# Stores by turns on two DMA queues, the wait for a free slot at TensorE, and the uneven rows moved from a load of x to the last weights

## The chip, the cores and the metric

The kernel runs on one core of a Trainium2 chip. The metric is the device time in microseconds (us), lower is better; the median of several runs counts.

## The reference, cut to what matters

A batch of 4096 rows has 32 fields of 64 numbers each. For each of the 496 pairs of fields (i, j) with i < j, field i goes through a 64 by 64 matrix of that pair, and the result is multiplied elementwise by field j. All is float32.

```python
_PAIRS = np.array(list(combinations(range(32), 2)), dtype=np.int32)
xi = x[:, IDX_I, :]          # x: (4096, 32, 64)
xj = x[:, IDX_J, :]
out = jnp.einsum('bpd,ped->bpe', xi, W) * xj     # W: (496, 64, 64)
```

The output has 4096 x 496 x 64 numbers, 520 MB; x has 33.6 MB and W 8.1 MB.

## The kernel before, in words

**Layout.** Fields and features lie on the partitions: a slab holds two fields (128 partitions), so there are 16 slabs. The batch is cut into 8 tiles (TILES) of 512 columns (COLS). The host lays out x, W and the output so that each transfer is contiguous in each row; the output is stored in blocks of 128 partitions x 512 columns, each with two pairs. A tile has 248 blocks.

**Steps.** The plan (lines 21 to 33) cuts a tile into 64 steps. A step "four" fills the four banks of one PSUM slot (four blocks), one VectorE instruction on 128 x 2048 numbers multiplies them with slab x_j (L207). The steps "across" (L213) do the same with two slabs; the steps "inner" (L219) make two blocks with two instructions on 64 partitions each. The first 16 steps of a tile read only slabs 0 to 7, which come with load 0; the later 48 need load 1 too. Slabs 0 to 7 are last read in step 47, slabs 8 to 15 in step 63 (load_free, L120).

**TensorE** (L226 to L246) waits for VectorE to have left the PSUM slot (two slots), for the load of x and, in the first tile, for the weights (four loads, W_LOADS, each with a quarter of the pairs in the order of use). Each bank is one matmul call on 64 rows; the trace shows two matmul instructions for each call, so a step has eight. The last of a step raises step_ready.

**VectorE** (L186 to L224) waits for step_ready and, where the step's first block is the first of a store, for the slot in the store ring (L192). The ring has four slots (STORE_SLOTS) of 16 blocks, 4 MB each; a slot is free when the store that last used it has landed. Each step raises step_done. There are 124 stores in all, 15.5 to a tile.

**Queues.** SyncE (SP) issues the four loads of weights (L164) and then every store, in order, each after the step that fills it (L169). At the end it waits for all stores (L171). ScalarE (ACT) issues the 16 loads of x (L179), two in each tile, each as soon as VectorE has done the last step that reads the slabs to be overwritten. ScalarE computes nothing. A store has 128 rows of 32 KB, a load of x 128 rows of 16 KB, a load of weights 128 rows of 15,872 B.

**The load in two parts.** One load of x, that of tile 4 (TILES // 2) and group 0, is issued as two transfers, rows 0 to 67 and rows 68 to 127 (x_load_rows, L150 to L154), and x_count gives the semaphore's value that follows from it.

Of the kernel before, what the change touches and what calls it, by code (L numbers as in the profile page):

```python
# [7 lines left out]
P = 2 * DIM  # L8
PAIRS = FIELDS * (FIELDS - 1) // 2
COLS = 512  # L10
SLABS = FIELDS // 2
LOAD_SLABS = 8
LOADS = SLABS // LOAD_SLABS
# [51 lines left out]
BLOCKS = len(BLOCK_PAIRS)  # L65
# [27 lines left out]
W_LOADS = 4  # L93
W_LOAD_PAIRS = W_PAIRS // W_LOADS
STORE_BLOCKS = 16


def field_interaction_kernel(nc: bass.Bass, x_dram: bass.AP, w_dram: bass.AP, out_dram: bass.AP):
    fp32 = mybir.dt.float32
    ALU = mybir.AluOpType  # L100

    TILES = x_dram.shape[0]
    N_STEPS = len(STEPS)
    BANKS = 4
    PSUM_SLOTS = 2
    STORE_SLOTS = 4
    STORES = out_dram.shape[0]
    assert STORES * STORE_BLOCKS == TILES * BLOCKS

    first_block, n = [], 0  # L110
    for step in STEPS:
        first_block.append(n)
        n += len(block_pairs(step))

    def slabs_read(step):
        if step[0] == "four":
            return {2 * step[1], 2 * step[1] + 1, step[2]}
        return set(range(2 * step[1], 2 * step[1] + 4))

    load_free = [max(o for o, s in enumerate(STEPS) if any(m // LOAD_SLABS == g for m in slabs_read(s)))  # L120
                 for g in range(LOADS)]
    w_load_end = [max((max(w) + 2 - 1) // W_LOAD_PAIRS for w in W_WINDOWS[:o + 1]) for o in range(N_STEPS)]

    def steps_of_blocks(n):

        t, last = divmod(n - 1, BLOCKS)
        return t * N_STEPS + max(o for o in range(N_STEPS) if first_block[o] <= last) + 1

    ctx = ExitStack()
    with ctx:  # L130
        def sem(name):
            return ctx.enter_context(nc.semaphore(name))

        w_t = ctx.enter_context(nc.sbuf_tensor("w_t", [P, W_PAIRS * DIM], fp32))
        x_t = ctx.enter_context(nc.sbuf_tensor("x_t", [P, SLABS, COLS], fp32))
        store_ring = ctx.enter_context(nc.sbuf_tensor("store_ring", [P, STORE_SLOTS * STORE_BLOCKS * COLS], fp32))
        products = ctx.enter_context(nc.psum_tensor("products", [P, PSUM_SLOTS, BANKS * COLS], fp32))

        x_loaded = [sem(f"x_loaded{g}") for g in range(LOADS)]
        w_loaded = [sem(f"w_loaded{c}") for c in range(W_LOADS)]  # L140
        step_ready = sem("step_ready")
        step_done = sem("step_done")
        stored = [sem(f"stored{s}") for s in range(STORE_SLOTS)]

        block = ctx.enter_context(nc.Block())

        def half(h):
            return slice(h * DIM, (h + 1) * DIM)

        def x_load_rows(t, g):  # L150

            if (t, g) != (TILES // 2, 0):
                return [slice(0, P)]
            return [slice(0, 68), slice(68, P)]  # L154

        def x_count(t, g):

            return 16 * sum(len(x_load_rows(u, g)) for u in range(t + 1))

        @block.sync  # L160
        def _(sp):
            for c in range(W_LOADS):
                at = slice(c * W_LOAD_PAIRS * DIM, (c + 1) * W_LOAD_PAIRS * DIM)
                sp.dma_start(w_t[:, at], w_dram[c]).then_inc(w_loaded[c], 16)  # L164
            for s in range(STORES):
                slot = s % STORE_SLOTS
                sp.wait_ge(step_done, steps_of_blocks((s + 1) * STORE_BLOCKS))
                at = slot * STORE_BLOCKS * COLS
                sp.dma_start(out_dram[s], store_ring[:, at:at + STORE_BLOCKS * COLS]).then_inc(stored[slot], 16)  # L169
            for slot in range(STORE_SLOTS):  # L170
                sp.wait_ge(stored[slot], 16 * len(range(slot, STORES, STORE_SLOTS)))  # L171

        @block.scalar
        def _(act):
            def load_x(t, g):
                if t:
                    act.wait_ge(step_done, (t - 1) * N_STEPS + load_free[g] + 1)
                for r in x_load_rows(t, g):
                    act.dma_start(x_t[r, g * LOAD_SLABS:(g + 1) * LOAD_SLABS, :].rearrange("p m b -> p (m b)"),  # L179
                                  x_dram[t, g, r]).then_inc(x_loaded[g], 16)  # L180

            for t in range(TILES):
                for g in range(LOADS):
                    load_x(t, g)

        @block.vector  # L186
        def _(dve):
            def ring(block):

                s, q = divmod(block, STORE_BLOCKS)  # L190
                if q == 0 and s >= STORE_SLOTS:
                    dve.wait_ge(stored[s % STORE_SLOTS], 16 * (s // STORE_SLOTS))  # L192
                return (s % STORE_SLOTS * STORE_BLOCKS + q) * COLS

            for t in range(TILES):
                x_seen = 0
                for o, step in enumerate(STEPS):
                    slot = (t * N_STEPS + o) % PSUM_SLOTS
                    block = t * BLOCKS + first_block[o]
                    while x_seen <= max(slabs_read(step)) // LOAD_SLABS:  # L200
                        dve.wait_ge(x_loaded[x_seen], x_count(t, x_seen))
                        x_seen += 1

                    dve.wait_ge(step_ready, t * N_STEPS + o + 1)
                    at = ring(block)
                    if step[0] == "four":
                        last = nc.vector.tensor_tensor(  # L207
                            store_ring[:, at:at + 4 * COLS].rearrange("p (q b) -> p q b", q=4),
                            products[:, slot, :].rearrange("p (q b) -> p q b", q=4),
                            x_t[:, step[2]:step[2] + 1, :].to_broadcast([P, 4, COLS]), ALU.mult)  # L210
                    elif step[0] == "across":
                        m = 2 * step[1] + 1
                        last = nc.vector.tensor_tensor(  # L213
                            store_ring[:, at:at + 4 * COLS].rearrange("p (n q b) -> p n q b", n=2, q=2),
                            products[:, slot, :].rearrange("p (n q b) -> p n q b", n=2, q=2),
                            x_t[:, m:m + 3:2, :].unsqueeze(2).to_broadcast([P, 2, 2, COLS]), ALU.mult)
                    else:
                        for h, m in enumerate((2 * step[1] + 1, 2 * step[1])):
                            last = nc.vector.tensor_tensor(  # L219
                                store_ring[half(h), at:at + 2 * COLS].rearrange("p (n b) -> p n b", n=2),  # L220
                                products[half(h), slot, 2 * h * COLS:2 * (h + 1) * COLS]
                                .rearrange("p (n b) -> p n b", n=2),
                                x_t[half(h), m:m + 3:2, :], ALU.mult)
                    last.then_inc(step_done, 1)  # L224

        @block.tensor  # L226
        def _(pe):
            for t in range(TILES):
                x_seen = w_seen = 0
                for o, step in enumerate(STEPS):  # L230
                    so_far = t * N_STEPS + o
                    slot = so_far % PSUM_SLOTS
                    if so_far >= PSUM_SLOTS:
                        pe.wait_ge(step_done, so_far - PSUM_SLOTS + 1)
                    while x_seen <= max(sender for _, _, sender, _ in matmuls(step)) // 2 // LOAD_SLABS:
                        pe.wait_ge(x_loaded[x_seen], x_count(t, x_seen))
                        x_seen += 1
                    while t == 0 and w_seen <= w_load_end[o]:
                        pe.wait_ge(w_loaded[w_seen], 16)
                        w_seen += 1  # L240
                    for (bank, h, sender, _), window in zip(matmuls(step), W_WINDOWS[o]):
                        at = window * DIM
                        last = nc.tensor.matmul(products[:, slot, bank * COLS:(bank + 1) * COLS],  # L243
                                                w_t[half(h), at:at + P], x_t[half(h), sender // 2, :],
                                                start=True, stop=True)
                    last.then_inc(step_ready, 1)  # L246
# [33 lines left out]
```

## Time and profile before

| | us |
|---|---|
| median of 3 runs | 1321.04 |
| lowest and highest run | 1320.99, 1321.98 |
| the profiled execution, its own time | 1321.59 |
| its span, first to last instruction | 1319.8 |

| engine | busy us | share of the span |
|---|---|---|
| TensorE, matmuls | 1038.5 | 79% |
| TensorE, weight loads (beside them) | 363.1 | 28% |
| VectorE | 1143.8 | 87% |

How to read it: an engine's share is an average over the whole span, and the DMA engines' share is a mean over sixteen of them. A queue's line in the profile gives its packets, bytes and the time that its packets took as a share of sixteen engines' span. The chain of waits follows the work that ended last back from the end; each of its pieces names the work that the next one waited for. In the windows, a packet's whole duration is counted where it begins, so that the share of a short window may be above 1.

### The profile page before, as it was taken

The numbers are of one execution on the slowest core, as the hardware profiler recorded it, in microseconds if no ns is written. First come the engines' busy times: TensorE is split into PE (matmuls) and PEld (weight loads), VectorE is DVE, ScalarE is ACT, GpSimd is POOL, SyncE is SP. The second block draws the span as 40 slices with busy tenths as digits, with TensorE's granted clock in tenths as the row PEclk, the third lists the DMA queues.
The fourth block names the chain that finished last, engine by engine and source line by source line (L and its number), as shares of the span: only waits on it lengthen the run. The fifth ranks groups of instructions, "written<-read, shape, count | busy, mean of one in ns | idle before, by whom it ended". The sixth has DMA issues, their size and how long they took to land.

```text
span 1319.8 us, 9063 instructions
## 1 busy us (share of the span) xinstructions
PE 1038.5 (79%) x4096; PEld 363.1 (28%) x4096; DVE 1143.8 (87%) x544; POOL 0.2 (0%) x4
## 2 busy tenths in 40 slices
PE   5998878887787787887688878788787887888880
PEld 1333322222222232222222223222232222222230
DVE  4999989998898898989789989889898998899990
POOL 0000000000000000000000000000000000000000
PEclk9999999999999999999899999999999998999995
DMA  9999999999999999999999999999999999999997
GB/s 404 429 428 423 433 427 432 436 426 427 432 431 433 422 432 429 435 433 421 427 433 432 430 427 428 429 433 433 428 423 435 430 435 421 432 433 431 433 433 314
DMA packets 20777, 562.36 MB, mean 426 GB/s; under 512 B 2307, under 2 KB 2307, under 8 KB 2307
## 3 DMA queue, kind: packets, MB, share of 16 engines
q1 hardware_dynamic: 18432, 528.23, 93.4%
q10 hardware_dynamic: 2307, 33.56, 6.0%
q8 instruction: 32, 0.52, 0.1%
q14 instruction: 6, 0.05, 0.0%
HBM read 41.68 MB, written 520.09 MB: 426 GB/s over the span
## 4 chain that ended last, share of the span: by engine, by line
DMA 65%; DVE 30%; PE 3%; issue 0%; DVEq 0%
DMA out_laid<-store_ring 64%; DVE store_ring L207 26%; PE products L243 3%; DVE store_ring L219 2%; DVE store_ring L213 2%; DMA x_t<-in_x 1%; DVEq L130 0%; DVEq L192 0%
## 5 line engine op out<-in xcount | busy, mean ns | idle before, releaser
L243 PE MATMUL products<-x_t,w_t 64*128 64x512 f32 x4096 | 1038.5, 628 | 248.6 <-DVE store_ring L207 205.2
L207 DVE TENSOR_TENSOR store_ring<-products,x_t 128x2048 f32<-128x2048 f32 x448 | 995.5, 2282 | 121.1 <-DMA out_laid<-store_ring 104.3
L243 PEld LDWEIGHTS products<-x_t,w_t 64*128 64x128 f32 x4096 | 363.1, 190 | 923.2 <-DVE store_ring L207 569.8
L213 DVE TENSOR_TENSOR store_ring<-products,x_t 128x2048 f32<-128x2048 f32 x32 | 73.2, 2289 | 21.0 <-PE products L243 19.7
L219 DVE TENSOR_TENSOR store_ring<-products,x_t 64x1024 f32<-64x1024 f32 x64 | 78.1, 1220 | 3.5 <-DMA out_laid<-store_ring 2.6
L267 POOL MEMSET const-uint8-127<- 128x1 uint8 x1 | 0.1, 103 | 0.0
L267 POOL MEMSET const-bfloat16-1.0<- 128x1 bf16 x1 | 0.1, 102 | 0.0
L267 POOL MEMSET const-float32-0.0<- 128x1 f32 x1 | 0.1, 99 | 0.2 <-issue 0.2
L267 POOL MEMSET const-float32-1.0<- 128x1 f32 x1 | 0.1, 99 | 0.0
## 6 DMA issues: line engine op xcount, KB each, us to landing
out_laid<-store_ring SPq DMA_DIRECT2D x124, 4096.0 KB, 30.4
x_t<-in_x ACTq DMA_DIRECT2D x15, 2048.0 KB, 20.0
w_t<-in_w SPq DMA_DIRECT2D x4, 1984.0 KB, 24.9
x_t<-in_x ACTq DMA_DIRECT2D x1, 1088.0 KB
x_t<-in_x ACTq DMA_DIRECT2D x1, 960.0 KB
```

The source lines that it names most:

```text
L207: last = nc.vector.tensor_tensor(store_ring[:, at:at + 4 * COLS].rearrange("p (q b) -> p q b", q=4), products[:, slot, :].rearrange("p (q ...
L213: last = nc.vector.tensor_tensor(store_ring[:, at:at + 4 * COLS].rearrange("p (n q b) -> p n q b", n=2, q=2), products[:, slot, :].rearran ...
L219: last = nc.vector.tensor_tensor(store_ring[half(h), at:at + 2 * COLS].rearrange("p (n b) -> p n b", n=2), products[half(h), slot, 2 * h * ...
L243: last = nc.tensor.matmul(products[:, slot, bank * COLS:(bank + 1) * COLS], w_t[half(h), at:at + P], x_t[half(h), sender // 2, :], start=T ...
L267: nc = _bacc.Bacc("TRN2", target_bir_lowering=False, num_devices=1, dynamic_dma_scratch_size=1024)
```

## The change

Four things are changed. Stores with an even number stay on SyncE's queue, and those with an odd number are issued on ScalarE's. ScalarE issues the loads of x between them, in the order in which their slabs come free and its stores are filled. VectorE no longer waits for a slot of the store ring: TensorE does, ahead of the matmul for bank 3 in the step whose first block is a store's first. The load of x for tile 4, group 0, is one transfer again, and the last load of weights (number 3) is issued as rows 0 to 67 and rows 68 to 127.

```diff
-        def x_load_rows(t, g):
-            if (t, g) != (TILES // 2, 0):
-                return [slice(0, P)]
-            return [slice(0, 68), slice(68, P)]
-        def x_count(t, g):
-            return 16 * sum(len(x_load_rows(u, g)) for u in range(t + 1))
+        def w_load_rows(c):
+            return [slice(0, 68), slice(68, P)] if c == W_LOADS - 1 else [slice(0, P)]
+        def store(queue, s):
+            slot = s % STORE_SLOTS
+            at = slot * STORE_BLOCKS * COLS
+            queue.dma_start(out_dram[s], store_ring[:, at:at + STORE_BLOCKS * COLS]).then_inc(stored[slot], 16)
 
         @block.sync
         def _(sp):
             for c in range(W_LOADS):
                 at = slice(c * W_LOAD_PAIRS * DIM, (c + 1) * W_LOAD_PAIRS * DIM)
-                sp.dma_start(w_t[:, at], w_dram[c]).then_inc(w_loaded[c], 16)
-            for s in range(STORES):
-                slot = s % STORE_SLOTS
+                for r in w_load_rows(c):
+                    sp.dma_start(w_t[r, at], w_dram[c, r]).then_inc(w_loaded[c], 16)
+            for s in range(0, STORES, 2):
                 sp.wait_ge(step_done, steps_of_blocks((s + 1) * STORE_BLOCKS))
-                at = slot * STORE_BLOCKS * COLS
-                sp.dma_start(out_dram[s], store_ring[:, at:at + STORE_BLOCKS * COLS]).then_inc(stored[slot], 16)
+                store(sp, s)
...
         @block.scalar
         def _(act):
             def load_x(t, g):
-                if t:
-                    act.wait_ge(step_done, (t - 1) * N_STEPS + load_free[g] + 1)
-                for r in x_load_rows(t, g):
-                    act.dma_start(x_t[r, g * LOAD_SLABS:(g + 1) * LOAD_SLABS, :].rearrange("p m b -> p (m b)"),
-                                  x_dram[t, g, r]).then_inc(x_loaded[g], 16)
-
-            for t in range(TILES):
-                for g in range(LOADS):
+                act.dma_start(x_t[:, g * LOAD_SLABS:(g + 1) * LOAD_SLABS, :].rearrange("p m b -> p (m b)"),
+                              x_dram[t, g]).then_inc(x_loaded[g], 16)
+
+            for g in range(LOADS):
+                load_x(0, g)
+            reloads = [((t - 1) * N_STEPS + load_free[g] + 1, t, g) for t in range(1, TILES) for g in range(LOADS)]
+            for s in range(1, STORES, 2):
+                filled = steps_of_blocks((s + 1) * STORE_BLOCKS)
+                while reloads and reloads[0][0] <= filled:
+                    free, t, g = reloads.pop(0)
+                    act.wait_ge(step_done, free)
                     load_x(t, g)
+                act.wait_ge(step_done, filled)
+                store(act, s)
 
         @block.vector
         def _(dve):
-            def ring(block):
-                s, q = divmod(block, STORE_BLOCKS)
-                if q == 0 and s >= STORE_SLOTS:
-                    dve.wait_ge(stored[s % STORE_SLOTS], 16 * (s // STORE_SLOTS))
-                return (s % STORE_SLOTS * STORE_BLOCKS + q) * COLS
-
...
-                    at = ring(block)
+                    at = block % (STORE_SLOTS * STORE_BLOCKS) * COLS
...
                     while t == 0 and w_seen <= w_load_end[o]:
-                        pe.wait_ge(w_loaded[w_seen], 16)
+                        pe.wait_ge(w_loaded[w_seen], 16 * len(w_load_rows(w_seen)))
                         w_seen += 1
                     for (bank, h, sender, _), window in zip(matmuls(step), W_WINDOWS[o]):
                         at = window * DIM
+                        if bank == 3:
+                            s, q = divmod(t * BLOCKS + first_block[o], STORE_BLOCKS)
+                            if q == 0 and s >= STORE_SLOTS:
+                                pe.wait_ge(stored[s % STORE_SLOTS], 16 * (s // STORE_SLOTS))
                         last = nc.tensor.matmul(products[:, slot, bank * COLS:(bank + 1) * COLS],
```

## Rows read from the trace of the kernel before

**Rows 1.** The page: span, and the two queues' packets, MB, share of 16 engines

```profile
span 1319.8 us, 9063 instructions
...
q1 hardware_dynamic: 18432, 528.23, 93.4%
...
q10 hardware_dynamic: 2307, 33.56, 6.0%
```

**Rows 2.** Waits of the whole span: us in total, times, longest us

```profile
DVE store_ring L207 <- DMA out_laid<-store_ring: 104.3, 82, 5.3
...
PE products L243 <- DMA x_t<-in_x: 16.0, 2, 14.5
```

**Rows 3.** The page: DMA issues, KB each, median us to landing

```profile
out_laid<-store_ring SPq DMA_DIRECT2D x124, 4096.0 KB, 30.4
...
x_t<-in_x ACTq DMA_DIRECT2D x15, 2048.0 KB, 20.0
```

**Rows 4.** Chain of waits: start us, us, what; moments after a store's landing

```profile
416.32 0.03 issue
...
543.90 0.03 issue
...
583.30 0.03 issue
...
675.88 0.03 issue
...
724.29 0.03 issue
...
763.01 0.03 issue
...
1241.35 0.03 issue
...
1280.45 0.03 issue
```

**Rows 5.** Windows of the tail: engines' busy us (instructions), PEclk, DMA share, GB/s

```profile
1304.00:1306.00 2.00, 0.00 (x0) 0.00 (x0) 0.00 (x0) 0.00 (x0) 0.50 0.84 360
...
1312.00:1314.00 2.00, 0.00 (x0) 0.00 (x0) 0.00 (x0) 0.00 (x0) 0.50 0.34 147
...
1316.00:1318.00 2.00, 0.00 (x0) 0.00 (x0) 0.00 (x0) 0.00 (x0) 0.50 0.15 66
```

**Rows 6.** DMA queues in windows 280:300, 605:635, 640:655: packets, MB, share

```profile
q10 hardware_dynamic: 144, 2.10, 24.5%
...
q10 hardware_dynamic: 114, 1.69, 13.4%
...
q10 hardware_dynamic: 25, 0.31, 4.9%
```

**Rows 7.** Timeline of ACT from 600 to 660, of PE from 635 to 655

```profile
605.41 45.65 ACTq L179 DMA_DIRECT2D x_t<-in_x  x3
...
649.87 3.70 PE L243 MATMUL products<-x_t,w_t 64*128 64x512 f32 x16 [1.55 <-DMA x_t<-in_x]
```

**Rows 8.** Windows and timeline of SP at the start; landing of the weights (L164)

```profile
29.00:31.00 2.00, 1.79 (x10) 0.69 (x8) 2.00 (x2) 0.00 (x0) 1.00 0.93 397
...
31.00:31.50 0.50, 0.50 (x4) 0.19 (x2) 0.50 (x1) 0.00 (x0) 1.00 2.29 981
...
0.73 1.98 SPq L164 DMA_DIRECT2D w_t<-in_w  x4
...
30.21 9.13 SPq L169 DMA_DIRECT2D out_laid<-store_ring  x2
...
DMA to landing us min/median/max: 13.5/24.9/31.3
```

**Rows 9.** Timeline of VectorE and TensorE: one refill, one step

```profile
336.03 8.88 DVE L207 TENSOR_TENSOR store_ring<-products,x_t 128x2048 f32<-128x2048 f32 x4 [1.74 <-DMA out_laid<-store_ring]
...
617.01 1.99 PE L243 MATMUL products<-x_t,w_t 64*128 64x512 f32 x8 [0.21 <-DVE store_ring L207]
```

More of the change, by code:

```diff
@@ L200, in _ @@
                     while x_seen <= max(slabs_read(step)) // LOAD_SLABS:
-                        dve.wait_ge(x_loaded[x_seen], x_count(t, x_seen))
+                        dve.wait_ge(x_loaded[x_seen], 16 * (t + 1))
                         x_seen += 1
                     dve.wait_ge(step_ready, t * N_STEPS + o + 1)
-                    at = ring(block)
+                    at = block % (STORE_SLOTS * STORE_BLOCKS) * COLS
                     if step[0] == "four":
@@ L235, in _ @@
                     while x_seen <= max(sender for _, _, sender, _ in matmuls(step)) // 2 // LOAD_SLABS:
-                        pe.wait_ge(x_loaded[x_seen], x_count(t, x_seen))
+                        pe.wait_ge(x_loaded[x_seen], 16 * (t + 1))
                         x_seen += 1
                     while t == 0 and w_seen <= w_load_end[o]:
-                        pe.wait_ge(w_loaded[w_seen], 16)
+                        pe.wait_ge(w_loaded[w_seen], 16 * len(w_load_rows(w_seen)))
                         w_seen += 1
```

## The prediction

> **What bounds the kernel now.** I read the page first. The DMA row stands at 9 in every slice but the last, TensorE and VectorE do not, and the two queues' packets take 93.4% and 6.0% of sixteen engines' span: 99.4% together [rows 1]. So nothing that only makes work ready earlier can pay; what pays is less time in packets on whichever DMA engine ends last. The waits say the same: VectorE stands 104.3 us for a free slot of the store ring, while TensorE stands 16.0 us for x, 14.5 of it at the start [rows 2]. A store lands 30.4 us after its issue [rows 3], three stores deep, so a DMA engine has some 20 us of stores queued when a slot comes free.
>
> Next I ask whether the sixteen engines end together. The windows of the tail say no: a share of 0.84 in 1304 to 1306, 0.34 at 1312 to 1314, 0.15 at 1316 to 1318 [rows 5], so five or six engines work at 1313 and about two at 1317. Everything is 99% busy, yet the last two engines set the end.
>
> Then I use the chain of waits as a clock of the last engine. Each link is "slot released, VectorE fills it, store lands", and its start is the moment at which the slowest engine finished a store [rows 4]. One link is four stores. Before the load of x with t = 4: 583.30 - 543.90 = 39.40 us, 9.85 a store. After it: 763.01 - 724.29 = 38.72, 9.68 a store. In the last link: 1280.45 - 1241.35 = 39.10, between the two. My reading: one engine is slow by 0.17 us in each store and was last before t = 4; at t = 4 engines of ordinary pace fell behind it; near the end it has caught up with them and is last, or as good as last, again.
>
> What happened at t = 4 is the load in 68 and 60 rows. An ordinary load is over within its window: 144 packets of the ACT queue in 280 to 300, and a median of 20.0 us to landing [rows 3, 6]. The split one was issued at 605.41 [rows 7], and 25 of its packets still come in 640 to 655; PE got it at 649.87 [rows 6, 7]. So its rows are not spread evenly. Over twelve stores and two loads of x the last engine needs 543.90 - 416.32 = 127.58 us before and 675.88 - 543.90 = 131.98 across the split [rows 4]: it cost the last engine of that time 4.4 us. A row of 32 KB takes 38.72 / 32 = 1.21 us, one of 16 KB 0.605. An engine that alternates x and store rows does one x row in 1.82 us; from 608 to 649 that is some 22 rows instead of 8. With about four such engines at 21 rows, 44 of 128 are left for twelve, 3.7 each: the others were relieved of about 4 rows, 2.4 us, and the slow engine with them (bounds: 0 and 8 rows, 0 and 4.9 us). The Trainium skill, DMA: Bandwidth & Descriptors, section "Why a DMA increments its semaphore by 16 and not by 1", has the number of engines as the largest one up to 16 that divides the rows: 4 for 68 (17 rows each), 15 for 60 (4 each). By that the heavy ones have 21 rows, eleven have 4 and one none, and my sum would be the same unless the slow one is the one with none. The trace agrees as far as it shows it, by the 25 late packets [rows 6].
>
> **The change, part by part.**
>
> *x of t = 4 in one piece.* Four engines lose 13 rows of 0.605 = 7.9 us of work; the slow one gets back its 4 rows, +2.4 us. PE's 1.6 us for this load goes [rows 2, 7]; nothing followed from it, the stores' backlog covered it.
>
> *Last weights in 68 and 60 rows.* 15,872 bytes a row, 0.586 us. The same four engines get 13 rows, 7.6 us, 0.3 less than before. The others are relieved of 4 rows, but to no use. The first store is issued at 30.21, while the weights are still moving (share 0.93 in 29 to 31), and the queue turns over to it at 31.0 to 31.5, when a share of 2.29 marks the start of sixteen store packets at once; the last weights land at most 31.3 us after an issue that came by 2.7, so no later than 34 [rows 8]. Relieved engines would be through at about 31.2 - 2.3 = 28.9 and find nothing until the first store arrives at about 31.1. So they idle some 2 us and start it when they do now. What is kept is the difference from 31.1 to their usual turn: 0 to 1, taken as 0.2. SP's fifth weight issue takes 0.5 us (1.98 for four, [rows 8]), 27 us ahead of the first store: nothing. PE needs these weights only in the last quarter of tile 0, past 100 us: a landing at 39 to 45 is covered.
>
> *Slot wait at TensorE.* It takes the place of VectorE's. Behind it stand the last quarter of this step's 1.99 us and all of the next step; VectorE waits for it through step_ready. A refill becomes 8.88 + 0.5 = 9.4 us [rows 9], under the 9.68 that the DMA needs for a store. Cover: 20 us of queued stores. Without that cover, 120 waits of 0.5 us would cost 60. Nothing else changes: the next step's products take 1.99 beside VectorE's 8.88 / 4 = 2.2.
>
> *Stores by turns.* 62 issues move from SP to ACT, which has only 16 loads to issue otherwise; at 0.5 us each they are 31 us on an idle sequencer. A load of x now stands behind ACT's stores: at worst one store at half rate (19.4 us), then its own 16 rows' turns (about 10 to 15), so 30 to 35 instead of 20.0 [rows 3]. It is wanted after sixteen steps, about four stores or 40 us later, so nothing is late; if it were, each of 14 loads would cost what it is over. The bytes of an engine are the same on either queue. Not shown before: two queues that both carry stores. Bounds: a gain of 0.6% (8 us) at most from idle time, at 99.4% busy [rows 1], and a loss of 31 us, worked out in the first rival. Nearest row: the start, where both queues are full of loads; the last weights land by 34 at the latest [rows 8], and 4 x 4.69 + 2 x 4.84 = 28.4 us of bytes leave 5 us for the way to the first packet and everything else, over 48 alternating rows an engine. Taken: 0.
>
> **Sum**, against the profiled 1321.59 (span 1319.8 and 1.8 around it): the slow engine +2.4 - 0.2 = +2.2; the four heavy ones, now last or 0.5 behind it, -0.3. The later rules: 1321.59 + 2.2 = 1323.8, and the median of the runs stands 0.55 below the profiled one: **1323.2 us**. This kernel's measurement tells about 0.2%, 2.6 us, from no change, so this counts as the same.
>
> **Rivals.**
>
> *Opening a second queue costs (slower).* The packets of an engine take 0.994 x 1319.8 = 1311.9 us [rows 1], while by the paces above its bytes are worth 124 x 9.68 + 16 x 4.84 + 4 x 4.69 = 1296.6. Of the 15.3 us between, up to 1.1 may go to each of the 14 loads of x that join running stores on the other queue; I take 0.5. If an ACT store that finds its queue empty costs the same, 62 of them cost 31 us on engines that run ahead, and those have at most some 14 us of lead to lose (from 1305 to 1319 in the tail, [rows 5]). The two stores of a pair also end nearly together, so a leading engine has one pair, 19.4 us, against 9.4 + 1 for the refill; a lead over 9 us runs it dry, now 18. It decides from the point where an ordinary engine has lost its whole lead and becomes the last. 31 - 14 = 17 us over at the full price, 62 x 1.1 - 14 = 54 at the far end, a few at a small one; I take 10, for 1331. Against: a last engine always has stores on both queues. Chance 0.2.
>
> *The slow engine is the one without a row (slower).* Then it gives back 4.9: 1325.7. Chance 0.08.
>
> *Loads of x come cheaper (faster).* If a load's extra time comes from opening an idle queue, a queue full of stores spares it: 14 x 0.5 = 7 us off the ordinary engines, and if the slow engine's 0.17 a store goes with SP's single queue, up to 21 off it; what ends last is then near 1314 to 1317. For: the slowness is tied to nothing that I see in the rows. Against: before t = 4 the slow engine shows no extra for loads. The Trainium skill, same page, section "Issuing engines are not separate DMA queues", has all queues on the same sixteen engines, so by it stores by turns bring nothing: 1323.2 stands by it, and 99.4% [rows 1] agrees. Chance 0.2.
>
> *Uneven weights do as well as uneven x* (the first store finds the relieved engines busy): -0.2 to +0.5, 1321.2. Chance 0.07.
>
> **Chances.** The forecast holds 0.45; with the rival that repeats the old time, same is 0.52. Slower 0.28, faster 0.20. The forecast's own range is 1321 to 1326; for 8 in 10 it reaches down to 1316 and up to 1331, the first rival's typical value, and leaves out the far ends of both.
>
> **What would show it.** The DMA share in 29 to 31 falls to about 0.3 to 0.5. The last engine of the early stores is 7 us later. 1.6 us of PE's wait for x at 650 is gone, and so is the step of 4.4 us. VectorE's waits for stores become PE's, of the same order of 100 us. x lands in 25 to 35 us. Links of the chain run at 39.4, the slow engine's pace, late in the run, and the tail shows one engine alone for 2 to 3 us. Wrong: any window in mid-run with a share under 0.97 that the last engine shares; links of 40 us or more without a load; links of 38.7 to the end.

## The result and the profile after

The changed kernel takes 1337.81 us, the median of 4 runs from 1335.3 to 1340.79; the kernel before takes 1321.32 (4 runs). The ratio is 1.0124, 95% interval 1.0112 to 1.0136: slower by 1.2%. The profiled execution took 1335.3 us, at the fast end of its four.

The page of the changed kernel: span, the chain's shares, the queues, the DMA issues with their median time to landing.

```profile
span 1333.2 us, 8946 instructions
...
q10 hardware_dynamic: 11232, 293.61, 51.7%
q1 hardware_dynamic: 9507, 268.18, 47.3%
...
DVE 61%; DMA 31%; PE 6%; issue 0%; DVEq 0%; ACTq 0%
...
out_laid<-store_ring SPq DMA_DIRECT2D x62, 4096.0 KB, 24.6
out_laid<-store_ring ACTq DMA_DIRECT2D x62, 4096.0 KB, 25.5
x_t<-in_x ACTq DMA_DIRECT2D x16, 2048.0 KB, 33.0
```

Beside [rows 1, 3]: packets fill 99.0% of sixteen engines' span, against 99.4%. In microseconds that is 0.990 x 1333.2 = 1319.9 in packets and 13.3 idle, against 0.994 x 1319.8 = 1311.9 and 7.9. So the span's 13.4 more us are about 8.0 in longer packets for the same bytes and 5.4 idle (a rounding of 0.1% is 1.3 us). Of the 7.9 before, nearly all lay in the tail [rows 5]; what lies there now is told below, and it is less, so the new idle time lies before the tail. The chain has turned too, from 65% DMA and 30% VectorE to 61% VectorE and 31% DMA. This is a row to distrust: the kernel with TensorE's wait alone (below) has 49% VectorE and 34% DMA at the old time, so moving the wait turns the chain without moving the end.

The waits of the changed kernel (total us, times, longest):

```profile
PEld products L244 <- DMA out_laid<-store_ring: 116.5, 21, 17.6
PE products L244 <- DMA out_laid<-store_ring: 102.1, 11, 16.7
...
PE products L244 <- DMA x_t<-in_x: 28.3, 4, 14.0
```

[rows 2] has 104.3 us in 82 waits of at most 5.3 us, but at VectorE. The kernel before with the wait moved to TensorE, and nothing else changed, is the fair comparison:

```profile
PEld products L245 <- DMA out_laid<-store_ring: 101.3, 93, 5.6
PE products L245 <- DMA out_laid<-store_ring: 39.0, 23, 4.8
```

At the weight loads (PEld), which stand ahead of the matmuls, the total has hardly moved, 101.3 and 116.5 us. But it was in 93 waits of at most 5.6 us, and it is now in 21 of up to 17.6. That is the row to look at. An even trickle of slots has become bursts: no slot for 17 us, then two at once.

How a burst comes about shows between 300 and 350 us. The timeline of the changed kernel, ACT's and SP's queue and TensorE (the brackets hold the idle time before, and what ended it):

```profile
295.89 0.35 ACTq L174 DMA_DIRECT2D x_t<-in_x  x1
305.26 17.92 ACTq L157 DMA_DIRECT2D out_laid<-store_ring  x2
...
314.05 57.11 SPq L157 DMA_DIRECT2D out_laid<-store_ring  x3
...
348.17 4.31 PE L244 MATMUL products<-x_t,w_t 64*128 64x512 f32 x10 [16.73 <-DMA out_laid<-store_ring]
```

And the issues of the windows 300 to 309 and 309 to 317, with the time to landing:

```profile
out_laid<-store_ring ACTq DMA_DIRECT2D x1, 4096.0 KB, 42.9
...
out_laid<-store_ring SPq DMA_DIRECT2D x1, 4096.0 KB, 24.4
```

A load of x goes into ACT's queue at 295.9, and ACT's store at 305.3 stands behind it. That store lands at 305.26 + 42.9 = 348.2. SP's next store is issued 8.8 us later and lands at 314.05 + 24.4 = 338.5, so the younger one overtakes the older by 9.7 us. The ring is refilled in order: TensorE needs the older one's slot next and stands for 16.73 us until 348.17, when that store has landed. By their landings, 16 of the 124 stores of the changed kernel land after a younger one; before, none does. What such a wait costs the DMA engines shows a little later, when the stores that were queued have run out:

```profile
355.00:360.00 5.00, 4.10 (x18) 1.51 (x20) 4.92 (x5) 0.00 (x0) 1.00 0.93 400
360.00:365.00 5.00, 4.58 (x20) 1.74 (x22) 5.00 (x3) 0.00 (x0) 1.00 0.91 387
```

That is 5 x (0.07 + 0.09) = 0.8 us of every engine's time, after a wait of 16.7: the queued stores still cover most of it.

The first idle time has another place. Windows at the start and the end, and TensorE's first slot wait:

```profile
29.00:31.00 2.00, 1.79 (x10) 0.67 (x8) 2.00 (x2) 0.00 (x0) 1.00 0.64 143
...
68.00:72.00 4.00, 3.33 (x16) 1.60 (x16) 3.51 (x3) 0.00 (x0) 1.00 0.55 238
72.00:76.00 4.00, 3.58 (x18) 1.22 (x16) 4.00 (x3) 0.00 (x0) 1.00 0.27 115
1312.00:1316.00 4.00, 0.00 (x0) 0.00 (x0) 0.26 (x1) 0.00 (x0) 0.72 0.95 410
1328.00:1330.00 2.00, 0.00 (x0) 0.00 (x0) 0.00 (x0) 0.00 (x0) 0.50 0.76 328
1330.00:1332.00 2.00, 0.00 (x0) 0.00 (x0) 0.00 (x0) 0.00 (x0) 0.50 0.08 33
```
```profile
63.77 6.58 PE L244 MATMUL products<-x_t,w_t 64*128 64x512 f32 x18 [7.33 <-DMA out_laid<-store_ring]
```

The same two windows of the kernel before:

```profile
68.00:72.00 4.00, 3.62 (x16) 1.07 (x12) 4.00 (x3) 0.00 (x0) 1.00 0.95 410
72.00:76.00 4.00, 3.75 (x16) 1.38 (x16) 4.00 (x2) 0.00 (x0) 1.00 0.94 401
```

From 68 to 72 nearly half of the engines stand idle, and from 72 to 76 nearly three quarters. The tail has lost its slope: 0.95 at 1312 to 1316 and still 0.76 at 1328 to 1330, some 2 us before the last packets, where [rows 5] fall over some 14 us. The engines now end nearly together: ordinary ones have spent their lead on idle time and longer packets.

### The profile page after: what moved, and what is told of

Same layout as the page of the kernel before. It is cut to its first block, busy times and chain, and to the rows that moved or that the text cites. A ratio compares the mean times of both kernels' runs of the same rounds, so it can differ in the third digit from the quotient of the medians.

```text
span 1333.2 us, 8946 instructions
## 1 busy us (share of the span) xinstructions
PE 1061.3 (80%) x4096; PEld 379.5 (28%) x4096; DVE 1136.9 (85%) x544; POOL 0.2 (0%) x4
## 4 chain that ended last, share of the span: by engine, by line
DVE 61%; DMA 31%; PE 6%; issue 0%; DVEq 0%; ACTq 0%
DVE store_ring L203 53%; DMA out_laid<-store_ring 30%; PE products L244 6%; DVE store_ring L215 4%; DVE store_ring L209 3%; DMA x_t<-in_x 1%; DVEq L130 0%; ACTq L174 0%; DVEq L200 0%
## 5 line engine op out<-in xcount | busy, mean ns | idle before, releaser
L244 PE MATMUL products<-x_t,w_t 64*128 64x512 f32 x4096 | 1061.3, 631 | 248.6 <-DMA out_laid<-store_ring 102.1
L244 PEld LDWEIGHTS products<-x_t,w_t 64*128 64x128 f32 x4096 | 379.5, 191 | 929.5 <-DVE store_ring L203 448.7
```

## The experiments

Each ratio is against the kernel before, run on the same chip (medians 1321.4 to 1321.7), with its 95% interval. "No split" means that no transfer anywhere is issued in 68 and 60 rows.

### Each part by itself

**Stores by turns only**, VectorE's wait and the split load of x as before:

```diff
-            for s in range(STORES):
+            for s in range(0, STORES, 2):
                 sp.wait_ge(step_done, steps_of_blocks((s + 1) * STORE_BLOCKS))
+                store(sp, s)
...
+            for s in range(1, STORES, 2):
+                filled = steps_of_blocks((s + 1) * STORE_BLOCKS)
+                while reloads and reloads[0][0] <= filled:
+                    free, t, g = reloads.pop(0)
+                    act.wait_ge(step_done, free)
+                    load_x(t, g)
+                act.wait_ge(step_done, filled)
+                store(act, s)
...
```

> The kernel before with one part of the change alone: stores by turns on SyncE's and ScalarE's queue, loads of x between ScalarE's. Theory A (a load of x in ScalarE's queue makes the next store there land late, the slots of the ring come free out of order, the refill stands, and the DMA engines run out of stores, so that an engine's lead over the slowest one is lost): most of the 16 us, 1330 to 1336, with single slot waits of over 10 us after loads of x. Theory B (the uneven weights at the start do it, by making the first four stores land late): 1321 to 1325. Theory C (an opening cost for each store on a second queue): 1330 or more too, but spread over all stores, with packets longer than 1.21 us and without slot waits over 10 us.

Measured: 1335.01 us, ratio 1.0102 (1.0088 to 1.0117), +13.4 us. Its longest waits for a slot are nearly as long as the changed kernel's, and they stand at VectorE, so they compare with [rows 2]:

```profile
DVE store_ring L216 <- DMA out_laid<-store_ring: 60.0, 18, 15.4
DVE store_ring L222 <- DMA out_laid<-store_ring: 36.1, 4, 16.4
```

14 stores are overtaken. This part alone is most of the loss. It has a second wait too: TensorE stands 18.2 us for the load of x in two parts, until 668.3, and the DMA share falls to 0.46 at 680 to 685. So in this kernel a late load of x drains the engines as well.

**Slot wait at TensorE only:**

```diff
-                if q == 0 and s >= STORE_SLOTS:
-                    dve.wait_ge(stored[s % STORE_SLOTS], 16 * (s // STORE_SLOTS))
...
+                        if bank == 3:
+                            s, q = divmod(t * BLOCKS + first_block[o], STORE_BLOCKS)
+                            if q == 0 and s >= STORE_SLOTS:
+                                pe.wait_ge(stored[s % STORE_SLOTS], 16 * (s // STORE_SLOTS))
```

> The kernel before with only the slot wait moved to TensorE ahead of bank 3. Theories A, B and C: 1321.0 to 1322, since a refill of 9.4 us stays under the 9.68 us that the DMA needs for a store, and two to three stores are queued. Theory D (the wait at TensorE lengthens each refill by more than I count, and this is what drains the queue): 1325 or more.

Measured: 1321.38 us, 0.9997 (0.9988 to 1.0006). It costs nothing.

**The uneven rows moved only**, on one queue of stores:

```diff
-            if (t, g) != (TILES // 2, 0):
-                return [slice(0, P)]
-            return [slice(0, 68), slice(68, P)]
+            return [slice(0, P)]
...
-                sp.dma_start(w_t[:, at], w_dram[c]).then_inc(w_loaded[c], 16)
+                for r in ([slice(0, 68), slice(68, P)] if c == W_LOADS - 1 else [slice(0, P)]):
+                    sp.dma_start(w_t[r, at], w_dram[c, r]).then_inc(w_loaded[c], 16)
...
-                        pe.wait_ge(w_loaded[w_seen], 16)
+                        pe.wait_ge(w_loaded[w_seen], 32 if w_seen == W_LOADS - 1 else 16)
```

> The kernel before with only the uneven rows moved from the load of x for tile 4 to the last weights. Theory A: plus 2.2 us, 1323.5, as predicted for the slow engine that gets its 4 rows of relief at a time when it has nothing to do; VectorE waits some 5 us for the first slot. Theory B: 1333 to 1338. If the relief were kept: 1321.

**No split at all**, the first hunk above alone:

> The kernel before with no transfer in 68 and 60 rows at all. By my count the slow engine has its 4 rows of 0.605 us back, plus 2.4 us: 1323.7, the same as with the split at the weights. If the slow engine is the one that got no row: plus 4.9, 1326. If the split never mattered: 1321.

Measured: 1323.82 and 1323.74 us, both 1.0016 (1.0007 to 1.0025), +2.2 and +2.1. Uneven weights do as well as no uneven rows at all, and the uneven load of x in tile 4 was worth 2.1 us. The tail with no split, 1316 to 1318 and 1318 to 1320, and then the same with uneven weights:

```profile
1316.00:1318.00 2.00, 0.00 (x0) 0.00 (x0) 0.00 (x0) 0.00 (x0) 0.50 0.08 33
1318.00:1320.00 2.00, 0.00 (x0) 0.00 (x0) 0.00 (x0) 0.00 (x0) 0.50 0.08 33
```
```profile
1316.00:1318.00 2.00, 0.00 (x0) 0.00 (x0) 0.00 (x0) 0.00 (x0) 0.50 0.27 115
1318.00:1320.00 2.00, 0.00 (x0) 0.00 (x0) 0.00 (x0) 0.00 (x0) 0.50 0.19 82
```

A share of 0.08 is one or two engines of sixteen, at 33 GB/s; all sixteen move 426. With no split one engine alone works at the end. With uneven weights three or four do, at the same time. In the chain of the kernel with no split the late stores of that one engine take 39.46 us for four (landings at 1243.13 and 1282.59), so 9.87 each against the 9.68 of ordinary ones. It isn't slow to the end: VectorE's last instruction ends at 1291.6, and the last three landings of the trace are 9.67 apart.

**Two queues with no split:** the changed kernel with weights and x in one piece each.

```diff
-            return [slice(0, 68), slice(68, P)] if c == W_LOADS - 1 else [slice(0, P)]
+            return [slice(0, P)]
```

> The changed kernel with the last weights in one piece again, so with no uneven rows anywhere: two queues and the wait at TensorE. Theory A (loads of x in ScalarE's queue unbalance the two queues): 1333 to 1336, with slot waits of over 10 us after loads of x; the first wait of 7 us at 64 us is gone. Theory B (uneven rows at the start are a large part): 1325 to 1328.

Measured: 1331.78 us (6 runs, 1329.14 to 1337.13), 1.0081 (1.0067 to 1.0095). That is +8.0 against no split on one queue, where stores by turns with the split load of x and VectorE's wait cost 13.4; the intervals of the two kernels overlap, and no run tells them apart. The weights' split costs 1337.8 - 1331.8 = 6.0 beside two queues, where it cost 0.1 on one. The profiled execution was the slowest of the six; one of its waits, and the two windows behind it:

```profile
1209.37 2.93 PE L244 MATMUL products<-x_t,w_t 64*128 64x512 f32 x6 [8.34 <-DMA out_laid<-store_ring]
```
```profile
1215.00:1220.00 5.00, 4.29 (x20) 1.64 (x18) 5.00 (x3) 0.00 (x0) 0.99 0.49 210
1220.00:1225.00 5.00, 4.58 (x22) 1.74 (x20) 5.00 (x3) 0.00 (x0) 1.00 0.68 288
```

VectorE works without a break there while half of the DMA engines stand: the slot came late, the refill takes its 9 us, and the engines had less than that queued. 5 x (0.51 + 0.32) = 4.2 us of every engine's time, in one place.

### Are two store queues dear by themselves?

Both kernels here leave out the 14 loads of x after tile 0, so that all tiles are computed from the first tile's x; no split. One has all stores on SP's queue, the other has them by turns.

```diff
-            for t in range(TILES):
-                for g in range(LOADS):
-                    load_x(t, g)
+            for g in range(LOADS):
+                load_x(0, g)
```

> Leaves out the fourteen loads of x after the first tile (every tile computes with the x of tile 0), one queue for the stores, no split. 14 x 4.84 = 68 us of transfers fall away, and some 0.5 us with each: 1323.7 - 68 - 7 = 1249 to 1256. It is the base for the next run.

> The same, without the fourteen later loads of x, with the stores by turns on two queues. Theory A: nothing unbalances the queues, so the same as f1 within 2 us. Theory C, pairing or an opening cost of each store on the second queue: slower than f1 by most of the 11 us that separate the two queues from one with the loads in place.

Measured: 1256.56 us (0.9508, 0.9496 to 0.9520) and 1256.69 us (0.9509, 0.9496 to 0.9521). The issues of the second, and the slot waits of the first and the second:

```profile
out_laid<-store_ring SPq DMA_DIRECT2D x62, 4096.0 KB, 30.4
out_laid<-store_ring ACTq DMA_DIRECT2D x62, 4096.0 KB, 30.4
```
```profile
DVE store_ring L204 <- DMA out_laid<-store_ring: 57.6, 68, 1.0
```
```profile
DVE store_ring L214 <- DMA out_laid<-store_ring: 62.3, 73, 1.0
```

Equal within 0.13 us, no store overtaken, no wait for a slot over 1.5 us. Two queues of stores cost nothing; with them falls every theory that charges each ACT store for itself. What costs is stores by turns together with loads of x. The stores of both queues land in 30.4 us at the median. The Trainium skill, DMA: Bandwidth & Descriptors, section "Queues, rings and completion order", says that an engine goes round the queues it has work for, a packet at a time. The equal 30.4 us on both queues agree.

### Where the loads of x go

**x on SP's one queue, between its stores**, one queue for everything, split of x kept:

```diff
+                while reloads and reloads[0][0] <= filled:
+                    free, t, g = reloads.pop(0)
+                    sp.wait_ge(step_done, free)
+                    load_x(sp, t, g)
...
```

> The kernel before with the later loads of x issued by SyncE too, between its stores, so that one queue carries everything in order; the split of tile 4's load is kept. Theory A (what costs is a load of x that makes one of two store queues fall behind the other, while the ring is refilled in order): no loss, 1319 to 1323, stores land in order, x lands in 28 to 38 us. Theory E (a load of x behind stores is itself late and TensorE waits for it): 1326 or more, with TensorE waiting for x.

Measured: 1323.25 us, 1.0014 (1.0006 to 1.0023). x lands in 29.6 us (33.0 in the changed kernel), no store is overtaken, and it costs 1.7 us. TensorE waits 4.5 us for x in mid-run against 14.3, and the longest wait for a slot is 11.8 us. So x at 29.6 us is not the loss, and neither is a long slot wait by itself, as long as all comes in order.

**Each later load of x halved, one half on each queue** (two store queues, no split): once as 64 rows each, once as four slabs each on all 128 rows.

```diff
+        def load_half(queue, n, t, g):
+            r = slice(n * DIM, (n + 1) * DIM)
+            queue.dma_start(x_t[r, g * LOAD_SLABS:(g + 1) * LOAD_SLABS, :].rearrange("p m b -> p (m b)"),
+                            x_dram[t, g, r]).then_inc(x_loaded[g], 16)
...
```
```diff
+            first = g * LOAD_SLABS + n * half_slabs
+            at = n * half_slabs * COLS
+            queue.dma_start(x_t[:, first:first + half_slabs, :].rearrange("p m b -> p (m b)"),
+                            x_dram[t, g, :, at:at + half_slabs * COLS]).then_inc(x_loaded[g], 16)
...
```

> The same kernel as e10, but each later load of x is issued as two halves of 64 rows, one on each queue, at the same point between the stores. Both queues then carry the same bytes. Theory A: the stores land in order again and the long slot waits go: 1324 to 1327, near the 1323.7 of one queue without a split. Theory C (two queues that share the engines land stores in pairs and so halve the stock of queued stores, whatever else they carry): 1330 to 1336, as before.

> As e7 (two queues with equal bytes, wait at TensorE, nothing uneven), but the two halves of a load of x are slabs 0 to 3 and 4 to 7 of the group, each on all 128 rows. In e7 the halves of 64 rows had packets of 16 KB of which 419 took over 0.7 us, against 18 in the kernel before. Theory A with row halves as the extra cost of e7: 1324 to 1328. Theory F (each load that opens beside running stores on both queues costs, however it is cut): 1331 to 1336.

Measured: 1335.8 us (1.0106, 1.0092 to 1.0121) with 64 rows, 1328.85 us (1.0060, 1.0048 to 1.0072) with slabs. In neither is a store overtaken. TensorE's slot waits with slabs:

```profile
PE products L259 <- DMA out_laid<-store_ring: 59.4, 15, 6.2
```

The long waits are gone (6.2 against 16.6 us), and the median is 2.9 of the 8.0 us lower. That difference isn't clear of the noise: the intervals, 1.0048 to 1.0072 and 1.0067 to 1.0095, overlap. The rows of 64 partitions do worse than the slabs by 7.0 us: after the first 60 us, 419 of their x packets take over 0.7 us, against 219 with whole loads on two store queues and 18 in the kernel before. So this split brings a cost of its own, and that run can't be read for the order. With slabs 5.1 us stay, and the sum by the page has them mostly in packets: 0.991 x 1327.1 = 1315.1 against 1311.3 for no split on one queue.

**x on GpSimd's queue**, a third one, beside two store queues and, as a control, beside one (VectorE's wait, no split in either):

```diff
+        @block.gpsimd
+        def _(pool):
+            for t in range(1, TILES):
+                for g in range(LOADS):
+                    pool.wait_ge(step_done, (t - 1) * N_STEPS + load_free[g] + 1)
+                    pool.dma_start(x_t[:, g * LOAD_SLABS:(g + 1) * LOAD_SLABS, :].rearrange("p m b -> p (m b)"),
+                                   x_dram[t, g]).then_inc(x_reloaded[g], 16)
...
```

> Two queues for the stores by turns, the later loads of x on GpSimd's queue, wait at VectorE, nothing uneven. Neither store queue has more than the other. Theory A: 1324 to 1328, and stores land in order. Theory C' (two queues for stores lose as soon as any load of x runs beside them): 1331 or more.

> The control for e13: one queue for the stores, the later loads of x on GpSimd's queue. All theories: near the 1323.7 of e4, 1322 to 1326; what GpSimd's queue costs by itself is to be taken off e13.

Measured: 1330.85 us (1.0075, 1.0062 to 1.0088) with two, 1324.02 (1.0018, 1.0009 to 1.0026) with one. No store is overtaken with two, and slot waits are at most 5.3 us; yet 6.8 us stay. The page has the packets at 99.7% of 1326.5 us, so 1322.5 of packet time against 0.992 x 1321.9 = 1311.3. The extra lies in ACT's stores, whose queue takes more of the span than SP's for fewer bytes:

```profile
q10 hardware_dynamic: 9216, 264.25, 47.4%
q1 hardware_dynamic: 9504, 268.18, 47.1%
```

Overtaking is thus not the whole cause: beside two store queues loads of x go with longer packets, even where the order holds.

**x halved by slabs on one store queue**, TensorE's wait, both halves on ACT's queue, also in tile 0:

> One queue for the stores, wait at TensorE, nothing uneven, each load of x as two transfers of 4 slabs on ScalarE's queue. If halving has no price: 1323.7 as e4. If it has the 5 us that e12 is over e4: 1327 to 1329.

Measured: 1328.52 us, 1.0056 (1.0042 to 1.0069), +4.8 against no split. This looks like the price of halving, but it lies at the start:

```profile
34.51 9.13 SPq L167 DMA_DIRECT2D out_laid<-store_ring  x2
```
```profile
31.00:33.00 2.00, 1.66 (x10) 0.60 (x8) 2.00 (x2) 0.00 (x0) 1.00 0.11 45
33.00:35.00 2.00, 1.79 (x10) 0.56 (x8) 2.00 (x2) 0.00 (x0) 1.00 0.00 0
```

With whole loads on one queue the first store is issued at 29.59, and the two windows have shares of 0.95 and 1.21. Here it comes 4.9 us later and the engines stand until then. That is all of the 4.8, and leaves nothing for halving 14 later loads on one store queue. So the 5.1 us above, where tile 0's loads are whole, are hardly the price of halving; beside two store queues no run has whole and halved loads that both keep the order.

### Can the order be kept, or the stock be the cause?

**Stores to the queue with fewer bytes:** two queues, no split; a store goes to SP after a load of x until the bytes are even again.

```diff
+            if ahead > 0:
+                sync_stores.append(s)
+                ahead -= 2
+            else:
+                scalar_work.append(s)
+                ahead += 2
...
```

> The changed kernel without uneven rows (as e10), but a store goes to the queue that has fewer bytes so far instead of by strict turns, so that after two loads of x on ScalarE's queue SyncE's gets one store more. Theory A (ScalarE's queue falls behind and the ring, refilled in order, waits for it): the waits of over 10 us go, 1325 to 1329, as in e12. Theory G (two stores under way at once leave too small a stock, whatever the balance): 1330 to 1334 as in e10.

Measured: 1340.56 us, 1.0146 (1.0132 to 1.0160).

```profile
q1 hardware_dynamic: 9936, 280.76, 49.4%
q10 hardware_dynamic: 10800, 281.02, 49.0%
```
```profile
PE products L257 <- DMA out_laid<-store_ring: 112.7, 13, 16.8
```

The bytes are even, and 14 stores are still overtaken: an ACT store issued at 171.15 needs 43.9 us, the SP store issued at 180.20 needs 25.1. Evenness over the run does not help the one store that stands behind x. This idea of mine was wrong, and made it worse.

**SP holds its next store while an earlier load of x is under way:**

```diff
+                while held and held[0][0] < filled:
+                    _, t, g = held.pop(0)
+                    sp.wait_ge(x_loaded[g], 16 * (t + 1))
...
```

> As e10 (two queues, wait at TensorE, nothing uneven), but SyncE does not issue a store while a load of x that was issued before it is under way. It adds waits and queues less. Theory A'' (SyncE's younger stores overtake ScalarE's older one behind the load of x, and the ring waits for the old one): the crossings go, 1325 to 1330. If crossings are only a symptom: as e10, 1331.8, or slower through the added waits.

Measured: 1337.0 us, 1.0119 (1.0106 to 1.0133). No store of ACT is overtaken any more, but five of SP's now are, by at most 7.3 us, three of them held until ACT's younger store had been issued. With overtaking as the cause I had expected 1325 to 1330; it came above the 1331.8 without the hold, where the other theory had it. But it doesn't decide between them, since a held store also takes work from the engines. Not a cure.

**Three slots in the ring** (one queue, no split), for the theory that the stock of queued stores is what two queues reduce:

```diff
-    STORE_SLOTS = 4
+    STORE_SLOTS = 3
```

> One queue, nothing uneven (as e4), but a ring of three slots instead of four, so that one store less is queued at any time. Theory G: it loses as two queues do, 1330 to 1336, the engines end together and the DMA share falls in mid-run. Theory A: the stock has little to do with it, 1323 to 1327.

Measured: 1324.02 us, 1.0018 (1.0009 to 1.0027), 0.3 us over four slots.

```profile
out_laid<-store_ring SPq DMA_DIRECT2D x124, 4096.0 KB, 20.6
```

A third of the stock is gone, 30.4 to 20.6 us, at no cost clear of the noise. A stock that is smaller by a third all the time is not what costs, at least on one queue.

**Stores of 8 blocks, 8 slots**, on one queue and on two (no split):

```diff
-STORE_BLOCKS = 16
+STORE_BLOCKS = 8
...
-    STORE_SLOTS = 4
+    STORE_SLOTS = 8
```

> One queue, nothing uneven (as e4), stores of 8 blocks in eight slots: the same memory, one refill is 4.4 us instead of 8.9, so more is queued when a slot comes free. Four slots are enough for one queue, so 1322 to 1325 by every theory; it is the base for g2.

> Two queues, nothing uneven (as e10), stores of 8 blocks in eight slots by turns. Theory G: the larger stock cures most of it, 1324 to 1327. Theory A: a load of x now delays the next store on ScalarE's queue by the same 10 us, two small stores' worth, and the ring still waits in order: 1328 to 1333.

Measured: 1330.15 us (1.0064, 1.0051 to 1.0077) and 1353.62 us (1.0238, 1.0224 to 1.0252). On one queue I expected no more than 1325: twice as many stores of 2 MB, in rows of 16 KB instead of 32, cost 6.4 us. Two queues add 23.5 on top, three times the 8.0 at full size. Both theories had said 1333 at most. ACT's stores then land in 33.3 us at the median and SP's in 18.5, and 112 of 248 are overtaken, so the queues have drifted apart and stay so. The store behind x explains the direction; the size I had wrong.

## Why the prediction was wrong, and where it was right

**The step that failed is "Stores by turns", with its "Taken: 0".** It measured +13.4 by itself. Inside the step I followed the load of x behind ACT's stores, and that came out right (33.0 us to landing; 30 to 35 said). I never followed the store that stands behind that load. It shares the engines with a younger store on SP's queue and lands after it. The cover that I named, 20 us of queued stores, was a sum over both queues; it needs the landings in ring order. What shows it: no loss without the loads of x (1256.69 against 1256.56), 16.73 us of wait that end with the overtaken store, and the engines' idle time in the table below.

**That is half of it.** The packets of each trace, added up, say where the time lies. All are us of the mean DMA engine: idle from 29 to 80 us, idle from there to 45 us before the end, idle in the last 45 us, and packets of stores, of x and of weights.

| kernel | 29 to 80 | mid-run | last 45 | stores | x | weights |
|---|---|---|---|---|---|---|
| before | 0.1 | 1.2 | 7.5 | 1212.4 | 78.7 | 19.5 |
| changed | 4.8 | 6.4 | 2.3 | 1212.9 | 84.7 | 21.8 |
| stores by turns only | 0.1 | 8.7 | 4.9 | 1213.8 | 84.4 | 19.3 |
| one queue, no split | 0.1 | 1.2 | 10.9 | 1211.5 | 78.7 | 19.5 |
| two queues, no split (its slowest run) | 0.0 | 14.5 | 4.1 | 1212.1 | 84.6 | 19.5 |
| two queues, x halved by slabs | 0.0 | 4.4 | 9.7 | 1209.3 | 84.4 | 19.6 |
| two queues, x on GpSimd's | 0.3 | 1.2 | 4.5 | 1222.5 | 78.4 | 19.4 |
| one queue, x on GpSimd's | 0.1 | 1.2 | 9.4 | 1212.9 | 78.6 | 19.5 |
| one queue for all | 0.1 | 1.4 | 9.7 | 1206.8 | 83.5 | 19.4 |

Idle time in mid-run goes with overtaking: over all kernels here it is 6.4 to 19.7 us where stores are overtaken and 1.1 to 5.3 where none is. In the changed kernel it is 5.2 us over the kernel before, the idle time at 68 to 76 is 4.7, and the tail gives back 5.2. The packets add 8.8 (8.0 from the rounded shares of the page): 6.0 in the loads of x, 2.3 in the weights (2.9 with the weights' split on one queue, at no cost in time), 0.5 in the stores. So the longer packets are mostly those of x where it stands in a queue behind stores. But with everything on one queue they are longer too, by 4.8, and there the stores are 5.6 shorter; and with x on GpSimd's queue it is ACT's stores that are longer. The loss needs both (the kernels without loads of x have 1241.2 and 1240.3 us of packets), and it does not need overtaking (x on GpSimd's queue). The runs that keep the order came at 1328.85 and 1330.85 where overtaking alone as the cause would have given 1324 to 1328. Why the packets are longer stays open; whether it is the mixing of reads from HBM with two streams of stores on one engine, no run shows.

**The first rival had the sign and the wrong mechanism.** It charged each ACT store that opens its queue, and a smaller stock. Both fell: the first by the pair without loads of x, the second, on one queue, by three slots. Its end, that ordinary engines lose their whole lead and then set the time, came true; the tail shows it. Its price of 10 was below what came, and the upper bound of the range, 1331, was taken at that typical value and not further into the bound of +31 us that the text itself had worked out. The rival in which x comes cheaper was wrong in its premise: packets got longer, not shorter. By the section "Issuing engines are not separate DMA queues" of DMA: Bandwidth & Descriptors (the Trainium skill), a second issuing engine only saves time on a sequencer; without loads beside the stores the runs agree, and with them the measured +13.4 us decides against it.

**Slot wait at TensorE: right**, 1321.38 against 1321.6.

**Weights in 68 and 60 rows: right on one queue, wrong in company.** On one queue I had +2.2, and +2.2 was measured, with the throughput falling in 29 to 31 us, 397 GB/s before [rows 8] and 298 with the weights' split alone:

```profile
29.00:31.00 2.00, 1.79 (x10) 0.69 (x8) 2.00 (x2) 0.00 (x0) 1.00 1.12 298
```

The share that I had named as the sign, 0.3 to 0.5, did not come there; the changed kernel has 0.64 and 143 GB/s. Nor does one engine end alone: the share of 0.27 and 0.19 in that kernel's tail is three or four engines, as the sum had them, the heavy ones last or nearly so. The rival with 4.9 us and the one in which uneven weights do as well as uneven x are out. But the sum added the two steps, and they don't add: 2.2 + 13.4 = 15.6 against 16.5 hides that the split costs 6.0 on two queues and 0.1 on one, both measured from no split. Time to landing of the first store of the changed kernel and of the second:

```profile
out_laid<-store_ring SPq DMA_DIRECT2D x1, 4096.0 KB, 33.5
...
out_laid<-store_ring ACTq DMA_DIRECT2D x1, 4096.0 KB, 23.8
```

The trace has sixteen landing events for each store, one for each engine: twelve of store 0 by 42.6 us and four at 60.5 to 63.7. Those four are the heavy engines. There store 0 waits behind the weights' extra rows in SP's queue, and store 1, in ACT's queue, is not behind them and shares the engine. Store 0 lands at 30.26 + 33.5 = 63.8, after store 1 (39.06 + 23.8 = 62.9). With the same split on one queue it needs 24.8 us and lands at 54.3, and VectorE's first slot wait, at 73.7, is 0.21 us. The changed kernel's is the 7.33 us at 63.77, and the light engines run dry: 4 x (0.45 + 0.73) = 4.7 us between 68 and 76. I had called the later landing of the weights covered, and looked only at who reads them.

**x in one piece: right on one queue**, where TensorE waits for x only at the start (14.0 us, with no split). In the changed kernel the 1.6 us at 650 have become 7.53, for the same load:

```profile
662.59 8.39 PE L244 MATMUL products<-x_t,w_t 64*128 64x512 f32 x24 [7.53 <-DMA x_t<-in_x]
```

So "nothing is late" was wrong: TensorE waits three times for x in mid-run, 14.3 us in all, the others 3.06 at 495 and 3.68 at 1146.

**What I had named as a sign of error came:** a mid-run window under 0.97 that all share, 0.27 at 72 to 76.

No kernel here beats the one before; the wait at TensorE alone equals it.

## What to carry to other kernels

A second queue onto the same DMA engines shares them with the first; a load of x behind stores here took 33.0 us to land instead of 20.0. For each transfer ask not only when it lands, but what stands behind it in its queue and which younger one on the other queue passes it. A ring that is refilled in order needs landings in order. There the longest value of a slot wait and the count say more than the total, compared at the same engine: at VectorE, 104 us in 82 waits of up to 5.3 stand for no loss, and 98 us in 24 waits of up to 16.4 for 1%. They don't see longer packets: with x on GpSimd's queue beside two store queues the waits look like those of the kernel before, 109 us in 76 of up to 5.3, and 6.8 us are lost. And parts that are harmless alone (uneven rows ahead of the first store) must be costed again with the queues that the other part sets up.

## What the hardware showed that I had not expected

- Loads of x beside two store queues go with longer packets: 1311.9 us of packets became 1319.9, mostly in x, and 1311.3 became 1322.5, in the stores, when the loads are on a third queue; without such loads two queues have 1240.3 against 1241.2.
- Kernels with two store queues and loads scatter more: 1329.1 to 1337.1 over 6 runs, against 1323.4 to 1324.2 over 11 on one queue.
- 4 MB stores in rows of 32 KB beat 2 MB stores in rows of 16 KB by 6.4 us of 1324.
- One of sixteen engines needs 9.87 us for its part of a store, where the others need 9.68, and with no split it works alone at the end. In the last three stores, after VectorE's last instruction, it needs 9.67 too. Relieving it by some rows of one load of x (4 by my estimate) is worth 2.1 us; the same split ahead of the first store, when nothing is queued, is worth nothing.
